# First loads in four semaphores, contexts and statistics held back, expert weights in pieces

### What is the reference?

```python
def reference(x, ctx_1024, ...):
    x = x + _L0_xattn_ref(_layernorm(x), ctx_1024, ctx_1024, ...)  # 16 heads, softmax over 154 context rows
    x = x + _L0_ffn_ref(_layernorm(x), ...)
    return x

# inside _L0_ffn_ref, _forward:
    h = rmsnorm(x, ln1_w)                  # q, k, v; rope; causal attention, 4 kv heads; gate; Wo
    x = x + out @ Wo + bo
    h2 = rmsnorm(x, ln2_w)
    top1 = jnp.argmax(h2 @ Wr + br, axis=-1).reshape(-1)
    u = jnp.einsum('td,edf->tef', xt, W1) + b1        # W1: 8 experts x 256 x 1024
    act = u1 * jax.nn.sigmoid(u2)
    y_all = jnp.einsum('teh,ehd->ted', act, W2) + b2
    return x + (the row of y_all that top1 names)
```

### Which lines change?

The first loads are split over four semaphores and issued in another order; the sum of Wq moves from the head of TensorE's program behind the first context's `kv`; two fills move from GpSimd to VectorE; one copy of the head mask moves into the weight scaling step. In the plan, `kv` of a later sequence b also needs `keys` of tile 8b - 5, `stats0` of a tile in the first sequence needs `split` of the tile before (`X - 1`), and `scale` needs `spread` of the first tile instead of its last `max`. The even W1 loads become eight planned pieces of half an expert, each behind a step of a later tile.

```diff
-        add(PE, 2600, at, c("kv"), x("load_ctx", 8 * b) if b else None, take=U)
+        add(PE, 2600, at, c("kv"), x("load_ctx", 8 * b) if b else None, x("keys", ST * b - 5), take=U)
...
-        add(DVE, 620, at, t("stats0"), old("rstd"), ("store_base", 0, k, b - 2) if b >= 2 else ("turn_q", 0, k, 0) if b else None)
+        add(DVE, 620, at, t("stats0"), old("rstd"), ("store_base", 0, k, b - 2) if b >= 2 else ("turn_q", 0, k, 0) if b else x("split", X - 1))
...
-    add(DVE, 2500, 9, ("scale", 0, 0, 0), ("max", 0, 0, 0))
+    add(DVE, 2500, 9, ("scale", 0, 0, 0), x("spread", 0))
...
-    add(ACTE, 200, X_BATCH * 3 + 30, ("load_even", 0, 0, 0), x("h2", 3 * ST - 1), x("scores", 3 * ST - 1, 2 * len(PAIRS) - 1))
+    for j in range(NE):
+        add(ACTE, 60, X_BATCH * 3 + 31 + 3 * j, ("load_even", j, 0, 0), x("h2", 3 * ST - 1), x("scores", 3 * ST - 1, 2 * len(PAIRS) - 1),
+            x("so_turn", 3 * ST + j // 2) if j % 2 else x("h2", 3 * ST - 1 + j // 2))
...
+        for_q = [(ones[:], a["ones"])]
+        for_kv, biases = [], []
+        for n, to in ((1, for_kv), (2, for_kv), (0, for_q), (3, biases)):
+            to.append((xw[:, n], a["xw"][n].rearrange("(k p) n -> p k n", p=P)))
         for n in (1, 2, 0, 3):
-            urgent.append((xw[:, n], a["xw"][n].rearrange("(k p) n -> p k n", p=P)))
-            urgent.append((xbias[:, n, :], a["xb"][n:n + 1, :].to_broadcast([P, D])))
+            biases.insert(-1, (xbias[:, n, :], a["xb"][n:n + 1, :].to_broadcast([P, D])))
+        for_keys = [(identf[:], a["identf"]), (which_f, a["which_head"])]
...
             sp.dma_start(ctxT[:], a["ctxT"][0].rearrange("(k p) n -> p k n", p=P)).then_inc(s_ctx, 16)
+            for dst, src in for_kv:
+                sp.dma_start(dst, src).then_inc(s_kv, 16)
             load_x(0, 0)
             load_xT(0)
+            for dst, src in for_q:
+                sp.dma_start(dst, src).then_inc(s_wq, 16)
+            for dst, src in for_keys:
+                sp.dma_start(dst, src).then_inc(s_keys, 16)
+            for dst, src in biases:
+                sp.dma_start(dst, src).then_inc(s_first, 16)
             load_xT(1)
-            for dst, src in urgent:
-                sp.dma_start(dst, src).then_inc(s_first, 16)
+            load_x(0, 1)
+            load_x(0, 2)
             for dst, src in small:
                 sp.dma_start(dst, src).then_inc(s_w, 16)
-            for j in range(1, ST):
+            for j in range(3, ST):
                 load_x(0, j)
...
                 if what == "kv":
+                    if b == 0:
+                        pe.wait_ge(s_kv, len(for_kv) * 16)
...
+                    if b == 0:
+                        pe.wait_ge(s_wq, len(for_q) * 16)
+                        for k in range(2):
+                            mm = pe.matmul(ps_o[:, 0:D], ones[:], xw[:, 0, k], start=(k == 0), stop=(k == 1))
+                        mm.then_inc(ev("wq_sum"), 1)
...
-                    for e in range(0, NE, 2):
-                        act.dma_start(W1[:, e], a["L0_ffn_W1"][e].rearrange("(k p) n -> p k n", p=P)).then_inc(s_big, 16)
+                    e, half = r // 2 * 2, r % 2
+                    act.dma_start(W1[:, e, half], a["L0_ffn_W1"][e][half * P:(half + 1) * P]).then_inc(s_big, 16)
...
-            dve.wait_ge(s_first, len(urgent) * 16)
-            dve.wait_ge(ev("cleared"), N_CLEARED)
+            for dst in (q_tok, qs_tok[:]):
+                own.link(dve.memset(dst, 0.0))
+            dve.wait_ge(s_keys, len(for_keys) * 16)
+            dve.tensor_copy(identb[:], identf[:])
+            own.link(dve.tensor_copy(Kx[0][RS:P].rearrange("p h n -> p (h n)"), which_f))
             dve.wait_ge(ev("wq_sum"), 1)
...
+            dve.wait_ge(ev("cleared"), N_CLEARED)
+            dve.wait_ge(s_first, len(biases) * 16)
```

More of the change, by code:

```diff
@@ L411, in ev @@
             return names[name]
+        s_kv = sem("s_kv")
+        s_wq = sem("s_wq")
+        s_keys = sem("s_keys")
         s_first = sem("s_first")
@@ L453, in build @@
         b_o_wide = Qs_room[1][:, 0:2 * P].rearrange("p (k n) -> p k n", k=2)
-        urgent = [(ones[:], a["ones"]), (identf[:], a["identf"]), (which_f, a["which_head"])]
+        for_q = [(ones[:], a["ones"])]
+        for_kv, biases = [], []
+        for n, to in ((1, for_kv), (2, for_kv), (0, for_q), (3, biases)):
+            to.append((xw[:, n], a["xw"][n].rearrange("(k p) n -> p k n", p=P)))
         for n in (1, 2, 0, 3):
-            urgent.append((xw[:, n], a["xw"][n].rearrange("(k p) n -> p k n", p=P)))
-            urgent.append((xbias[:, n, :], a["xb"][n:n + 1, :].to_broadcast([P, D])))
+            biases.insert(-1, (xbias[:, n, :], a["xb"][n:n + 1, :].to_broadcast([P, D])))
+        for_keys = [(identf[:], a["identf"]), (which_f, a["which_head"])]
         small = [
@@ L478, in build @@
         NW = len(small)
-        N_CLEARED = 25
+        N_CLEARED = 23
         class Own:
@@ L574, in fill @@
                 pool.wait_ge(ev("cleared"), n)
-            for dst in (*Vx, *Vr, Va[0][:], Va1[:], *(Kx[i][0:RS, :, P:P + KR] for i in range(2)), q_tok, qs_tok[:], ks_tok[:]):
+            for dst in (*Vx, *Vr, Va[0][:], Va1[:], *(Kx[i][0:RS, :, P:P + KR] for i in range(2)), ks_tok[:]):
                 fill(dst, 0.0)
@@ L597, in _ @@
                         pool.wait_ge(ev("q_split"), X - 1)
+                    if X == 0:
+                        pool.wait_ge(s_first, len(biases) * 16)
                     root("mv0", X + 1, rstd[X % 2][:], mv[0][:, 1:2], EPS_LN, "rstd")
@@ L869, in _ @@
             pe.sem_inc(ev("so_T"), 1)
[L870 to L873, removed]
             for what, r, k, b in plan.steps[PE]:
@@ L896, in _ @@
             mm.then_inc(ev("bits_set"), 1)
-            pe.wait_ge(s_big, 2 * NE * 16)
+            pe.wait_ge(s_big, (NE + NE // 2 + NE) * 16)
             def turn_rows(m, i, n):
@@ L1249, in setup_step @@
                     dve.tensor_copy(b_o_wide, ln_rows[:, :, 2:3].to_broadcast([P, 2, P])).then_inc(ev("scaled"), 1)
+                    own.link(dve.tensor_copy(Kx[1][RS:P].rearrange("p h n -> p (h n)"), which_f))
                 if r == 2:
```

### What did one profiled run look like?

How to read it: one execution, slowest core, us unless ns; L and a number is a source line. 1 busy time by engine, 2 the same in 40 slices (tenths; PEclk the granted TensorE clock), 3 DMA queues, 4 the chain that set the end, 5 groups by cost and what they waited for, 6 DMA issues and landing times. The chain is left out here.

```text
span 1142.3 us, 21259 instructions
## 1 busy us (share of the span) xinstructions
PE 960.5 (84%) x6757; PEld 530.0 (46%) x6759; DVE 763.3 (67%) x1944; ACT 524.4 (46%) x721; POOL 553.6 (48%) x762
## 2 busy tenths in 40 slices
PE   3766877899989899989899997589783699999995
PEld 2444444345445445535544454354221366666663
DVE  2868899768789878878988877587405344444442
ACT  0023344666664656655456765357671222222220
POOL 5126564456566656655565655366410144444342
PEclk9688899999999999999999999799896699999998
DMA  7323344214324433443323432621615422222220
GB/s 186 87 51 75 66 93 84 61 43 79 66 47 108 88 61 70 84 76 70 61 61 67 78 70 47 207 61 40 204 49 189 151 69 63 66 69 69 69 64 33
DMA packets 194105, 93.74 MB, mean 82 GB/s; under 512 B 157985, under 2 KB 187041, under 8 KB 193985
## 3 DMA queue, kind: packets, MB, share of 16 engines
q1 hardware_dynamic: 186784, 67.83, 27.6%
q0 software_dynamic: 4992, 15.34, 4.4%
q10 hardware_dynamic: 2240, 9.44, 2.4%
HBM read 41.07 MB, written 13.76 MB: 48 GB/s over the span
## 5 line engine op out<-in xcount | busy, mean ns | idle before, releaser
L967 ACT ACTIVATE E<-ps_u 128x1024 f32<-128x1024 f32 (+1 forms) x384 | 372.5, 990 | 251.9 <-PE ps_u L763 113.9
L836 PE MATMUL ps_o<-E,Va 128*32 128x512 f32 x1152 | 159.7, 627 | 15.5 <-ACT E L967 11.9
L911 PE MATMUL ps_u<-W,E 128*128 x312 | 142.5, 600 | 0.6 <-DVE E L1342 0.6
L821 PE MATMUL ps_u<-W 97*128 97x512 bf16 x396 | 118.9, 385 | 12.2 <-ACT E L967 9.3
L1143 DVE TENSOR_REDUCE mx<-ps_m 128x3 f32<-128x462 f32 x192 | 108.6, 578 | 29.4 <-PE ps_m L753 27.9
L710 PE MATMUL ps_m<-b 128*128 128x256 f32 (+1 forms) x384 | 122.5, 442 | 2.7 <-DVE x2r L1233 1.3
L591 POOL TENSOR_TENSOR h_rs<-safe_h_rs,minus_half 128x20 f32<-128x20 f32 x32 | 117.3, 3667 | 2.7
L956 ACT ACTIVATE ps_u<-b 128x1024 f32 x39 | 40.0, 1028 | 122.4 <-DVE E L1353 95.2
L753 PE MATMUL ps_m<-Kx,W 96*128 96x154 bf16 x512 | 68.1, 236 | 25.9 <-issue 15.3
L710 PEld LDWEIGHTS ps_m<-b 128*128 128x128 f32 x384 | 69.6, 195 | 39.1 <-issue 9.3
L636 POOL TENSOR_SCALAR_AFFINE_SELECT E<-E 128x1024 f32<-128x1024 f32 x64 | 70.9, 1116 | 30.6 <-ACT E L967 30.2
(11 more groups left out here) (195 smaller groups left out, 1697.3 us busy)
## 6 DMA issues: line engine op xcount, KB each, us to landing
b<-in_b ACTq DMA_DIRECT2D x8, 640.0 KB, 11.0
W<-in_x SPq DMA_DIRECT2D x32, 128.0 KB, 2.6
b<-in_xT SPq DMA_DIRECT2D x32, 128.0 KB, 2.3
token_rows<-base SPq DMA_DIRECT2D x32, 128.0 KB, 1.7
token_rows<-h SPq DMA_DIRECT2D x32, 128.0 KB, 2.3
W<-in_L_ffn_W ACTq DMA_DIRECT2D x4, 1024.0 KB, 10.2
W<-in_L_ffn_W SPq DMA_DIRECT2D x4, 1024.0 KB, 10.0
W<-in_L_ffn_W SPq DMA_DIRECT2D x8, 512.0 KB, 8.9
```

The costliest lines, as they stand in the source:

```text
L821: mm = pe.matmul(dst[:, (g % 2) * 512:(g % 2) * 512 + 512], Kst[0:RS + 1, b % 2, g, i * P:(i + 1) * P], Qs[Y % N_QS][0:RS + 1, HQ * g:HQ * ...
L836: mm = pe.matmul(ps_o[32 * g:32 * g + 32, :], Va[b % 2][:, i, g], E[e][:, (g % 2) * 512:(g % 2) * 512 + 512], start=(r == FIRST[n]), stop= ...
L911: mm = pe.matmul(dst, xT[i][:, k * P:(k + 1) * P], w, start=False, stop=(k == 1), skip_group_check=True)
L967: act.activation(E[e][:, 0:width], ps_u[i][:, 0:width], ACT.Exp).then_inc(rd, 1)
```

### How fast was the old version?

| | |
|---|---|
| time, median of 3 runs | 1141.88 us (1139.67 to 1142.72) |
| profiled execution: time, span | 1144.05 us, 1142.3 us |
| mean granted TensorE clock | 0.939 |
| busy share: TensorE, VectorE, ScalarE, GpSimd | 84%, 67%, 46%, 48% |
| TensorE busy, first 60 us | 33.04 us |
| TensorE busy, 60 to 220 us | 121.19 us of 160 |
| TensorE busy, 220 to 700 us | 437.26 us of 480 |

### What was expected?

The prediction took TensorE to bound the long middle, with the change acting at three places where it waits. Gains of 11 (front), 8 (score buffers) and 5 (expert load) sum to 24 us, giving 1118 us, range 1101 to 1136.

### Faster or slower?

The kernel now needs 2.5% less time.

The changed kernel took 1112.95 us (median of 4 runs, 1107.15 to 1115.88) against 1140.78 us before, a ratio of 0.975 with a 95% interval of 0.9726 to 0.9775. The profiled execution took 1115.88 us, its span 1114.2 us.

A forecast was written before the change was run, and what follows sets the result against it.

The forecast's parts named there:

- the front: At the kernel's start: first key about 20 us earlier, less 8 to 10 us for two later contexts; net 11 us.
- score buffer: Third context taking one of two wide PSUM buffers only when needed, not at 54.53 us, ends TensorE waits: 8 us.
- the expert loads: Eight half loads, each behind a later tile, instead of four megabyte loads issued together: 5 us back.
- The start of the projections: First projections begin near 6 us instead of 13.48, with the context weights on a semaphore of their own.
- The bound of the SyncE queue and the first key: Transposition of q issued behind all loads, last at 27.48 us; first key at 38 to 42, about 20 earlier.
- The postponed contexts: Two later contexts move into a stretch where TensorE is nearly full and cost 8 to 10 us there.
- The other side: Postponed contexts and spread pieces stall transpositions, the earlier front waits at VectorE: near 1147 us; chance of slower 0.06.

### Why was the prediction right in its sum and not in all of its steps?

It forecast 1118 us (1101 to 1136), from 11 us in the front, 8 from a score buffer and 5 from the expert loads; 1112.95 us was measured.

**The main cause.** (Gains here are against the runs of the kernel before made beside each, 1139.95 to 1141.87 us; times of steps are from one profiled execution of each kernel.) Two waits hid each other in the first 34 us, and the change takes both away; this makes 16.9 us of the 27.7 by which the rope step of the last tile (the rotation of its q and k, on VectorE) comes earlier. In the kernel before, TensorE runs in program order into the second context's projection, at 31.57 us, whose data the SyncE queue issues behind all first loads; VectorE, in its own order, stands at the second tile's x until 26.34 us, and only then splits the first context's keys for TensorE.

```profile
31.57 3.78 PE L719 MATMUL ps_u<-b,ctxT 128*128 128x256 f32 x8 [8.14 <-DMA ctxT<-in_ctxT]
...
36.95 1.09 PE L734 MATMUL ps_u<-identb,W 128*96 128x128 bf16 x16
```

With the contexts held back alone the kernel took 1133.78 us (8.1 us gained): TensorE then waits 12.33 us for VectorE. With everything changed except the held contexts it took 1138.46 us (1.5 gained, the expert pieces included): TensorE then waits 14.33 us for the second context. Both together, with the expert loads still in one burst, gave 1117.41 us (24.5 gained). At the first tile's rope step the held contexts alone are 3.0 us ahead of the kernel before, the rest alone 0.1, and both together 16.9. The step that shows both waits gone is the one in which TensorE turns (transposes) the first context's keys:

| kernel | turned at | first key | first rope | time |
|---|---|---|---|---|
| before | 36.95 us | 60.92 | 80.2 | 1140.78 |
| held contexts alone | 33.43 | 58.22 | 77.2 | 1133.78 |
| all but the held contexts | 35.25 | 58.71 | 80.1 | 1138.46 |
| all of the change | 19.88 | 43.87 | 63.3 | 1112.95 |

The further 9.3 us by which the lead grows from the first tile's rope to the eighth's are not of this pair: with the contexts held back alone it grows there by 9.6 (3.0 to 12.6).

That matmuls start and complete in program order is also what the Trainium skill says, in "PSUM — Partial Sum Buffer", section "Engine vs sequencer instructions"; the trace agrees: with the contexts not held back, nothing of the first tile runs on TensorE during the 14.33 us wait.

**The start of the projections.** Forecast near 6 us, measured 5.39, and worth nothing: with TensorE waiting for all first loads, until 13.08 us, the kernel took 1109.86 us, its interval overlapping the change's. The forecast treated the start as part of the gain. It is not, because the first transposition of q is issued at 28.33 us in any case, or 28.90 with the late start; the keys of the first context were then turned at 27.47 us instead of 19.88, and the first key came at 44.68 instead of 43.87.

**The bound of the SyncE queue and the first key.** The forecast had the first key bound by the transposition of q, issued behind all loads: at 38 to 42 us, about 20 us earlier. It was measured at 43.87, 17 earlier. The kind of bound was right: VectorE waits 8.09 us for that transposition. The forecast took the load at 27.48 us for the last ahead of it, but two more follow in the kernel before, at 27.95 and 28.43 us. The second of them, the third tile's transposed x, is issued at 27.77 us after the change, and TensorE waits 9.64 us for it.

**The postponed contexts.** Forecast as costing 8 to 10 us, the second and the third context together, where TensorE is full: too much, as far as the runs show. The lead falls by 5.2 us at the third context. For the second no cost can be read: between the first and the sixth rope, where it lies, the lead falls by 3.7 us, but with the second context left in the front it falls there by more, 6.6.

**The score buffer.** Forecast at 8 us, from TensorE's waits for the exponentials while the third context holds one of the two wide buffers. This step is not borne out as the forecast had it. The waits were real and did go: 11.4 us from 60 to 220 us in the kernel before (5.0, 3.6 and the row below), 1.4 in the changed one.

```profile
PE ps_u L769 <- ACT E L967: 2.8, 4, 0.9
```

```profile
PE ps_u L788 <- ACT E L988: 1.2, 1, 1.2
...
PE ps_u L794 <- ACT E L988: 0.2, 1, 0.2
```

But a buffer held does not cost what such rows add up to. With the third context moved from 54 to 81 us, its buffer still held until 211 us, the kernel took 1127.9 us, against 1123.98 without the long hold: at most 4 us or so, not told from zero. Against the kernel with no context held back (1138.46 us) it gains 10.6. In their profiled executions 5.9 us stand at the first tile's rope, as the third context no longer lies ahead of the first key, and 7.5 more are won between the ropes of tiles 6 and 7, which are 22.5 us apart instead of 30.0. The same gap shrinks from 31.6 to 21.0 us under the whole change. These windows lie around it, before and after:

```profile
206.00:240.00 34.00, 28.82 (x266) 13.80 (x265) 23.81 (x61) 20.55 (x25) 12.26 (x16) 0.95 0.23 49
```

```profile
190.00:212.00 22.00, 20.95 (x179) 10.71 (x177) 19.52 (x50) 15.42 (x21) 15.90 (x22) 1.00 0.32 70
```

TensorE is busy for 28.82 of 34 us before and for 20.95 of 22 after, so the larger part of what the gap loses is work that TensorE no longer does there, and not waiting. What makes the gap is not shown: the order of steps that the plan fixes, the place of the third context, or the buffer, which comes back 15.6 us into the gap before and 4.3 us into it with the third context moved.

**The expert loads.** Forecast at 5 us for eight half loads in place of four issued together; between the ropes of tiles 27 and 28 the change saves 7.2 us, and putting the burst back costs 7.6 there (4.5 between the medians). The mechanism was right, a transposition stuck behind the loads: 9.72 us with the burst, 3.89 without. The loads are issued by ScalarE and the transposition by SyncE; that such queues all run on the same 16 DMA engines and interleave is stated by the Trainium skill, "Trainium Kernel Development and Optimization", section "Key Constraints", and the trace fits it: the DMA engines were busy for 0.91 of 720 to 740 us before, with both under way.

**The other side.** The forecast's way to a loss was that spread pieces and postponed contexts stall transpositions where nothing hides them, and the front only waits at VectorE instead. It did not come: the pieces save 7.2 us, the third context costs 5.2, and 27.7 us of lead are left at the last tile's rope.

**The sum.** The sum came out near in part by luck. The contexts' cost, 8 to 10 us, was too high, which offsets a front that came 17 us earlier and not 20. The 8 us of the score buffer have a counterpart in the 9.3 us won from the first to the eighth rope, but the hold that was to explain them is worth at most about 4.

Left open: whether it is the second tile's x loaded earlier or its statistics put later that frees VectorE; the two were not tried apart, nor the order of the weight scaling. Open too is what makes the gap between the ropes of tiles 6 and 7.

### What carries over to other kernels?

Where engines run in a fixed order, look for the step that stands ahead of the first useful work and waits for something issued late; move it behind that work even though it may then cost time in a full stretch (5.2 us for the third context here, against 25.5 that holding the contexts was worth within the change). When two waits end within a few microseconds of each other, either fix alone shows little (3.0 and 0.1 us at the first rope here) and both together much more (16.9): a fix that does not pay may be half of one that does. Start times are no gain by themselves: follow what the first result waits for next before counting one.

### What did the runs show of the hardware?

Within the changed kernel an earlier start of TensorE went with a lower clock for longer. The windows view from 20 to 50 us, first the changed kernel, then the one whose first matmul waits for all loads:

```profile
20.00:50.00 30.00, 15.61 (x104) 10.72 (x104) 18.39 (x45) 2.54 (x3) 4.57 (x9) 0.51 0.55 124
```

```profile
20.00:50.00 30.00, 17.58 (x129) 11.89 (x129) 25.37 (x65) 2.54 (x3) 6.08 (x12) 0.66 0.60 118
```

In the changed kernel the granted clock is at its lower level, 1.2 GHz, for nearly all of that stretch (0.51), with idle times of 4.11 us before it and 9.64 us in it among short bursts of work; in the other it is there for two thirds of it (0.66), after a later and denser start. The kernel with the expert loads in one burst starts early in the same way (5.93 us) and had 0.54. The start alone is not shown to be the cause: with no context held back TensorE also starts early (5.13 us), and the clock there was 0.63. The projection of a tile (4 matmuls) took 2.07 us at 31.43, where it took 1.13 at 14.64. The kernel with the late start was not slower; its profiled span was 1109.7 us against 1114.2.
